# Chunked delta rule: inverses four chunks at a time, and TensorE's recurrence matmuls in a new order

**Profile.** One profiled execution on the slowest core, in us unless ns is written; L12 is line 12 of the kernel. 1 busy time (PEld: TensorE's weight loads), 2 busy tenths in 40 slices (PEclk: granted clock), 3 DMA queues, 4 the chain that ended last, 5 costly groups with the idle time before them and its releaser, 6 DMA issues. The chain is left out here.

```text
span 5563.4 us, 69977 instructions
## 1 busy us (share of the span) xinstructions
PE 3961.8 (71%) x22220; PEld 2320.7 (42%) x22220; DVE 2686.6 (48%) x3946; ACT 1849.5 (33%) x3142; POOL 1776.3 (32%) x2443
## 2 busy tenths in 40 slices
PE   3665997565538505599999999999999842038898
PEld 2235886532427403244444444444444322015454
DVE  3636210177310053566666666666667555951111
ACT  0301221111101102266666666666666600000111
POOL 0000000022020200266666666666666600000343
PEclk7856665576569858799999999999999965569999
DMA  4033224821144354776666676666666431020443
GB/s 131 30 120 87 73 60 97 253 71 46 47 162 151 109 177 154 240 230 213 212 215 212 209 220 212 214 216 207 210 215 216 150 95 61 0 72 31 112 112 79
DMA packets 550366, 795.76 MB, mean 143 GB/s; under 512 B 101857, under 2 KB 444542, under 8 KB 545675
## 3 DMA queue, kind: packets, MB, share of 16 engines
q1 hardware_dynamic: 507785, 715.51, 40.5%
q10 hardware_dynamic: 26914, 51.12, 3.5%
q0 software_dynamic: 15360, 25.00, 2.1%
HBM read 451.33 MB, written 339.53 MB: 142 GB/s over the span
## 5 line engine op out<-in xcount | busy, mean ns | idle before, releaser
L2083 ACT ACTIVATE att_PT<-att_ps 128x512 f32<-128x512 f32 x2048 | 1178.0, 596 | 682.8 <-PE att_ps L2026 641.4
L2026 PE MATMUL att_ps<-att_Q,att_K 105*128 105x512 bf16 (+7 forms) x2048 | 697.5, 348 | 138.5 <-ACT att_PT L2083 105.4
L2133 DVE TENSOR_REDUCE att_mh<-att_ps 128x1 f32<-128x768 f32 (+6 forms) x832 | 525.6, 657 | 385.0 <-PE att_ps L2005 377.4
L2005 PE MATMUL att_ps<-att_K,att_Q 111*128 111x512 bf16 (+7 forms) x2752 | 677.7, 329 | 0.2 <-DVE att_mh L2136 0.2
L2127 DVE TENSOR_REDUCE att_mh<-att_ps 128x1 f32<-128x1024 f32 x448 | 547.6, 1222 | 265.0 <-PE att_ps L2005 264.3
L2035 PE MATMUL att_ps<-att_PT,att_V 128*32 128x512 f32 x4096 | 557.8, 617 | 0.8 <-ACT att_PT L2083 0.8
L2227 POOL TENSOR_TENSOR att_stage<-att_stage,att_one 128x256 f32<-128x256 f32 x512 | 314.2, 614 | 570.4 <-ACT att_stage L2099 549.6
L2026 PEld LDWEIGHTS att_ps<-att_Q,att_K 105*128 105x128 bf16 (+1 forms) x2048 | 202.6, 99 | 637.5 <-ACT att_PT L2083 534.4
L2198 POOL TENSOR_TENSOR att_near<-att_near,att_nm 128x384 f32<-128x384 f32 (+1 forms) x512 | 398.7, 800 | 0.0
L514 PE MATMUL moe_ps<-moe_xT,moe_win 128*128 128x256 f32 (+1 forms) x1024 | 345.4, 496 | 44.3 <-ACT moe_xT L538 44.3
L2099 ACT COPY att_stage<-att_ps 128x512 f32<-128x512 f32 x512 | 297.8, 582 | 47.4 <-PE att_ps L1980 47.2
(11 more groups left out here) (333 smaller groups left out, 5879.4 us busy)
## 6 DMA issues: line engine op xcount, KB each, us to landing
att_band<-att_sheared SPq DMA_DIRECT2D x512, 384.0 KB, 4.2
att_sheared<-att_stage SPq DMA_DIRECT2D x475, 384.0 KB, 3.0
moe_win<-in_l_w SPq DMA_DIRECT2D x32, 1024.0 KB, 5.3
att_sheared<-att_stage SPq DMA_DIRECT2D x37, 512.0 KB, 3.5
moe_wout<-in_l_w SPq DMA_DIRECT2D x16, 1024.0 KB, 8.5
att_Q<-q ACTq DMA_DIRECT2D x186, 64.0 KB, 3.8
att_K<-k ACTq DMA_DIRECT2D x186, 64.0 KB, 3.7
fir_band<-in_fir_bands ACTq DMA_DIRECT2D x16, 576.0 KB, 8.6
```

Source lines behind the costliest of these rows:

```text
L2005: mm = pe.matmul(bank[:, lo * P:hi * P], Q[b][0:rows, i * P:(i + 1) * P], K[b][0:rows, (j0 + lo) * P:(j0 + hi) * P], start=not adds, stop= ...
L2026: mm = pe.matmul(bank[:, lo * P:hi * P], K[p][0:rows, j * P:(j + 1) * P], Q[p][0:rows, (4 * q + lo) * P:(4 * q + hi) * P], start=True, sto ...
L2083: act.activation(PT[:, n % PTS, :], ps[:, 4 + n % 2, :], ACT.Exp, scale=SCALE).then_inc(sem["pt"], 1)
L2133: v.reduce_max(mh[:, i, at:at + 1], cols_of(x, y), AX.X)
```

**Old kernel.**

| | before |
|---|---|
| median of three runs (lowest, highest) | 5563.5 us (5563.13, 5568.7) |
| the profiled execution: time, span | 5565.2 us, 5563.4 us |
| mean granted TensorE clock over the span | 0.813 |
| busy shares of the span, PE / DVE / ACT / POOL | 71% / 48% / 33% / 32% |
| first `A` of the delta rule on VectorE | at 381.1 us |
| first `pm` on TensorE (start of the recurrence) | at 499.0 us |
| TensorE busy from 605 to 893 us (288 us) | 283.4 us, granted clock 0.65 |

**Task.**

```python
def _delta_rule(q, k, v, beta):          # CHUNK = 32 in the reference
    q = _l2norm(q); k = _l2norm(k)
    v = v * beta[..., None]; kb = k * beta[..., None]
    ...                                  # split into chunks
    A = jnp.where(tril_strict, kb @ jnp.swapaxes(k, -1, -2), 0.0)
    inv = solve_triangular(eye + A, jnp.broadcast_to(eye, A.shape), lower=True)
    u = inv @ v
    w = inv @ kb
    def step(S, xs):
        q_i, k_i, u_i, w_i = xs
        attn = jnp.where(tril, q_i @ jnp.swapaxes(k_i, -1, -2), 0.0)
        u_adj = u_i - w_i @ S
        o_i = q_i @ S + attn @ u_adj
        S = S + jnp.swapaxes(k_i, -1, -2) @ u_adj
        return (S, o_i)
    S, o = jax.lax.scan(step, S0, (qs, ks, us, ws))
```

**Modification.** Inverses are taken in four rounds of four chunks; `A` and `Tb` hold eight chunks in place of sixteen, and the blocks of a round lie one to a partition. Only the first four chunks' products stand ahead of the first substitution; chunks 4 to 7 follow before the recurrence, and the products of chunk t+8 are made in slot t. The substitution of the next round stands in two slots of every four (0 and 1, 4 and 5, 8 and 9). `A` is scaled in one instruction per chunk, without the mask. In a slot, TensorE now runs all output matmuls on new values, then all state matmuls on new values, then `turns`, `z2`, `key_query`, `x2` and `key_products`, and at the end all state matmuls on the old state and all output matmuls on it. State and output share the banks 6 and 7; scores move to banks 4 and 5, and transposes to 2 and 3. ScalarE copies the output in the next slot, behind `WU`. The first loads of two chunks and three constants go to ScalarE's queue.

```diff
-    C, U, HC = S // P, B * H0, S // P // 2
-    Q4, BLK = 32, 32 * 32
+    C, U = S // P, B * H0
+    Q4, BLK, PER = 32, 32 * 32, 4
+    KEPT = 2 * PER
     V_STORES = 16 * B * (1 + P // 32)
-    ROUNDS = (0, 2, HC, HC + 2, C)
-    AHEAD_A, SUBST_SLOTS = 11, 5
...
+        A = ph.sb("A", [P, KEPT, U, P])
+        X, T = ([ph.sb(f"{s}{i}", [P, BLK]) for i in range(2)] for s in ("X", "T"))
+        outer = ph.sb("outer", [P, 16 * 16])
+        Tb = ph.sb("Tb", [P, KEPT, U, 64])
...
+                def load_key(c):
+                    if c >= 4:
+                        sp.wait_ge(sem["kk_prod"], c - 3)
+                    load(kf[c % 4], kT_d, c, k_first[c % 4])
+
+                def load_eye(x):
+                    sp.dma_start(T[x % 2][:], a["eye32"].broadcast_to([P, BLK])).then_inc(eye_in[x], 16)
...
-                for c in range(C):
-                    if c + 3 < C:
-                        sp.wait_ge(sem["kk_prod"], c + 1)
-                        load(kf[c % 3], kT_d, c + 3, k_first[c % 3])
-                    if c < 3:
-                        load_all(c)
-                    if c == HC:
-                        diagonals_in(0)
-                    if c == AHEAD_A:
-                        inverses(0)
+                for c in range(PER):
+                    load_key(c)
+                load_eye(0)
+                for c in range(PER):
+                    diagonals_out(c)
+                diagonals_in(0)
+                for c in range(PER, KEPT):
+                    load_key(c)
+                load_eye(1)
+                load_all(2)
+                inverses(0)
+                store_v(0)
+                store_v(1)
+                for c in range(PER, KEPT):
                     diagonals_out(c)
                 diagonals_in(1)
-                store_v(0)
-                store_v(1)
+                for c in range(KEPT, KEPT + 2):
+                    load_key(c)
                 for c in range(C):
-                    if c == 5:
-                        inverses(1)
+                    x, at = divmod(c, PER)
+                    if at == 0 and x and x + 1 < C // PER:
+                        diagonals_in(x + 1)
                     if c + 3 < C:
                         sp.wait_ge(sem["vtok_ready"], c + 1)
                         sp.wait_ge(sem["pm_ready"], c + 1)
                         load_all(c + 3)
+                    if c + KEPT < C:
+                        diagonals_out(c + KEPT)
+                    if c + KEPT + 2 < C:
+                        load_key(c + KEPT + 2)
+                    if at == 1 and x + 1 < C // PER:
+                        inverses(x + 1)
+                    if c + 2 < C:
+                        store_v(c + 2)
                     sp.wait_ge(sem["o_ready"], c + 1)
...
                 def key_products(c):
...
+                    k, bank = kf[c % 4], 2 if c >= KEPT else 6 * (c % 2)
                     for u, i, po in units:
                         kk = k[po:po + DK, i // KT, i % KT]
-                        mm = pe.matmul(by_head(6 * (c % 2), u), kk, kk, start=True, stop=True)
+                        mm = pe.matmul(by_head(bank, u), kk, kk, start=True, stop=True)
                     mm.then_inc(sem["kk_prod"], 1)
 
                 def key_query(c):
+                    pe.wait_ge(qkv_in[c % 3], 16 * 3 * B * (c // 3 + 1))
+                    if c >= 2:
+                        pe.wait_ge(sem["pm_ready"], c - 1)
+                    elif c:
+                        pe.wait_ge(sem["attn_ready"], c)
...
+                def turns(c):
                     pe.wait_ge(qkv_in[c % 3], 16 * 3 * B * (c // 3 + 1))
                     if c >= 2:
                         pe.wait_ge(sem["wu_ready"], c - 1)
                     elif c:
-                        pe.wait_ge(sem["attn_ready"], c)
...
-                    for bank, t, done in ((4, k_in, "k_turned"), (5, v_in, "v_turned")):
+                    for bank, t, done in ((2, k_in, "k_turned"), (3, v_in, "v_turned")):
...
-                    pe.wait_ge(sem["attn_ready"], min(t + 2, C))
+                    if t:
+                        pe.wait_ge(sem["A_ready"], min(t + KEPT, C))
                     for u, i, po in units:
                         mm = pe.matmul(quad(2, u), TT[t % 2][:, u], RV[t % 2][:, u], start=True, stop=True)
                     mm.then_inc(sem["wu_prod"], 1)
...
                     pe.wait_ge(sem["wu_ready"], t + 1)
                     if t:
                         pe.wait_ge(sem["S_ready"], t)
-                    pe.wait_ge(sem["ktok_ready"], min(t + 2, C))
-                    pe.wait_ge(sem["vtok_ready"], min(t + 2, C))
+                    pe.wait_ge(sem["ktok_ready"], t + 1)
+                    pe.wait_ge(sem["attn_ready"], min(t + 2, C))
                     for u, i, po in units:
                         at = (i % 2) * (P + DK)
                         mm = pe.matmul(ps[po:po + DK, 4 + i // 2, at:at + P + DK], wu[:, u, 0:DK], ak[:, u], start=True, stop=True)
                     mm.then_inc(sem["pm_prod"], 1)
+                    if t:
+                        pe.wait_ge(sem["o_ready"], t)
+                    for u, i, po in units:
+                        pe.matmul(by_head(6, u, DK), ak[:, u, 0:P], wu[:, u, DK:], start=(i == 0 or not t), stop=not t)
+                    for u, i, po in units:
+                        mm = pe.matmul(state(u), ak[:, u, P:], wu[:, u, DK:], start=not t, stop=not t)
+                    if not t:
+                        mm.then_inc(sem["o_prod"], 1)
+                    if t + 2 < C:
+                        turns(t + 2)
                     if not last:
                         z2(t + 1)
                     if t + 2 < C:
                         key_query(t + 2)
                     if not last:
                         x2(t + 1)
+                    if t + KEPT < C:
+                        key_products(t + KEPT)
                     pe.wait_ge(sem["pm_ready"], t + 1)
-                    for u, i, po in units:
-                        out = state(po, po + DK)[:, i // 2, i % 2]
-                        mm = pe.matmul(out, ak[:, u, P:], wu[:, u, DK:], start=True, stop=not t)
-                        if t:
-                            mm = pe.matmul(out, IM[po:po + DK, i], old[po:po + DK, i], start=False, stop=True)
-                    mm.then_inc(sem["s_prod"], 1)
                     if t:
-                        pe.wait_ge(sem["o_ready"], t)
-                    for u, i, po in units:
-                        out = by_head(6, u, DK)
-                        mm = pe.matmul(out, ak[:, u, 0:P], wu[:, u, DK:], start=True, stop=not t)
-                        if t:
-                            mm = pe.matmul(out, QeT[po:po + DK, i], old[po:po + DK, i], start=False, stop=True)
-                    mm.then_inc(sem["o_prod"], 1)
-                    if t + 2 < C:
-                        turns(t + 2)
+                        for u, i, po in units:
+                            pe.matmul(state(u), IM[po:po + DK, i], old[po:po + DK, i], start=False, stop=False)
+                        for u, i, po in units:
+                            mm = pe.matmul(by_head(6, u, DK), QeT[po:po + DK, i], old[po:po + DK, i], start=False, stop=i == U // 2 - 1)
+                        mm.then_inc(sem["o_prod"], 1)
...
                     act.copy(WU[:], banks_of(2)).then_inc(sem["wu_ready"], 1)
+                    if t:
+                        output(t - 1)
                     if not last:
                         x1_out(t + 1)
+                    if t + 2 < C:
+                        tokens(t + 2)
+                    if not last:
                         z2_out(t + 1)
                         x2_out(t + 1)
-                    act.wait_ge(sem["o_prod"], t + 1)
-                    if t >= 2:
-                        act.wait_ge(stored[t % 2], 16 * B * (t // 2))
-                    act.copy(heads_of(O[t % 2][:]), ps[:, 6:8, 0:U // 2 * DK].rearrange("p a (s d) -> p a s d", d=DK)).then_inc(sem["o_ready"], 1)
-                    if t + 2 < C:
-                        tokens(t + 2)
+                output(C - 1)
...
-                def keep_lower(c):
+                def by_beta(c):
+                    bank = 2 if c >= KEPT else 6 * (c % 2)
                     v.wait_ge(sem["kk_prod"], c + 1)
-                    for u in range(U):
-                        v.scalar_tensor_tensor(A[:, c, u], by_head(6 * (c % 2), u), beta[:, c, u:u + 1], lower[:], ALU.mult, ALU.mult).then_inc(sem["A_ready"], 1)
+                    if c >= KEPT:
+                        v.wait_ge(sem["z2_prod"], c - KEPT + 1)
+                        v.wait_ge(x_out[(c - KEPT) // PER], 16 * 4 * PER)
+                    scale = heads_of(beta[:, c, :].unsqueeze(2)).broadcast_to([P, 2, U // 2, P])
+                    v.tensor_tensor(heads_of(A[:, c % KEPT]), ps[:, bank:bank + 2, :].rearrange("p a (s c) -> p a s c", c=P), scale, ALU.mult).then_inc(sem["A_ready"], 1)
 
                 def attn(c):
```

(115 more changed lines are left out.)

61 lines of the change are left out of this document (25 added, 36 removed).

**Predicted.** The prediction took TensorE to bound the delta rule's recurrence. Its terms, -133 (slots) + 8 (key products) - 37 (start) + 24 (stalls) = -138 us, gave 5425 us, with a range of 5380 to 5480.

**After the run.** The kernel now needs 2.4% less time.

The changed kernel takes 5428.9 us (median of 4 runs, 5422.5 to 5437.1) against 5563.3 us before: a ratio of 0.9759, 95% interval 0.974 to 0.9778. The profiled execution has a span of 5421.4 us, 142.0 us less.

The account below looks back on a forecast made before the run.

Parts of the forecast that it names:

- Alternation is dear, a group cheap: State and output matmuls of a slot: 14.1 us alternating, 2 x 2.6 = 5.2 us if each kind is grouped.
- The strongest case against a gain: State and output stages: accumulating onto old results is the price, 14.1 us stay, six 12 us stalls; 5606 us; slower 0.03.
- Saving of a plain slot: State and output stages of the recurrence: 8.9 us less in each of 15 slots, 133 us in all.
- key products: Products of eight chunks move into the recurrence's slots: 1 us each, 8 us back.
- Stall of the substitutions: Six slots holding substitutions of 12 chunks, two transfers around them: 4 us of stall each, 24 us back.
- Start: Ahead of the recurrence: products from 46 to perhaps 20 us, first substitution from 36 to 25; some 37 us less.
- the 15 slots: Slots of the recurrence after the first: the two stages take 8.9 us less in each, 133 us in all.

**Why the prediction was right in its sum, and where its terms missed.**

The kernel became faster by 2.4% (5563.3 to 5428.9 us; 5425 us had been forecast). The main cause is the grouping of TensorE's recurrence matmuls by their number of contraction rows. In the old order each matmul of 128 rows, on the new values, is followed by one of 64 rows, on the old state; in the new order all of one kind run before the other. With this one edit alone in the old kernel it took 5391.0 us (ratio 0.969, interval 0.9652 to 0.9728); with the whole change but the old alternating order it took 5573.2 us (ratio 1.0021, 1.0 to 1.0042).

- **Alternation is dear, a group cheap: right.** The forecast read this from the first slot of the old kernel, which has no old state: its state matmuls took 0.6 us in a group and its output matmuls under 2.0 us, where a usual slot took 4.2 and 9.9 us for twice as many. In the changed kernel the four groups take 0.61 us (state, new values), 1.93 us (output, new values), 0.67 us (state, old state) and 1.05 us (output, old state). The Trainium skill, "TensorEngine Tiling (Array Packing)", Key Properties, names a mechanism for this: changing the tiling mode, unlike changing only the tile, drains TensorE. The runs agree: alternating 128-row with 64-row matmuls, one state matmul took 0.26 us at a granted clock of 0.96, against 0.08 us in a group, so by this estimate a change cost about 0.18 us; and within a group of 64-row matmuls, where partitions 0 to 63 alternate with 64 to 127, one took 0.08 us all the same. With the 64-row weights padded with zeros to 128 rows, the same alternating order took 4.8 us for both stages. With each partner one matmul later but still of 64 rows, they took 12.7 us.
- **Not the price of accumulating: right.** The strongest case against a gain was that the price belonged to accumulating onto old results. The grouped old-state matmuls accumulate too, at 0.08 us each for the state, and the run with partners one apart kept its price though nothing accumulated straight behind a first write.
- **Saving of a plain slot: mis-sized.** For a slot without substitution or key products 8.9 us were forecast, from the state and the output stage alone; the slot fell from 26.6 to 14.0 us, 12.6 us. The stages gave 9.8 us. The other 2.8 us come from matmuls that did not change: transposes, `z1` and `WU`, which stood behind the output stage, took 6.6 us at a granted clock of 0.50 and take 3.6 us at 1.00. Of the 9.8 us, too, some belong to the clock: in a slot that still ran at 0.50 the two output groups took 3.6 + 2.0 = 5.6 us, against 3.0 us at 1.00 and 9.9 us for the alternating stage at 0.50; so of the 6.9 us that the output stage gave, 4.3 us are the order and 2.6 us the clock. The clock came back with the grouping: with the alternating order put back, the changed kernel's slot again ran at 0.64. The forecast priced matmuls at what they took and left the clock out.
- **Stall of the substitutions: mis-sized.** 4 us for each of six slots were forecast, 24 us. From the first `IM` to the last, 14 intervals of 14.05 us, the last at its 11.5 us, and 1.1 us for each of eight key products (1 us had been forecast) would be 217 us; they took 288.0 us, so 71 us went to stalls and to the low clock behind them. In one such slot VectorE idled for 10.8 us until blocks had come back from DRAM (their read was issued 3.7 us before it went on), TensorE then stood for 7.1 us behind `QeT`, and the next slot ran at a clock of 0.50. Reading the blocks back earlier won 15 us of the stage. Some 11.5 us of the 71 lie in two slots that hold no substitution at all (19.1 and 22.7 us, at clocks of 0.84 and 0.65).
- **Start: right in size.** 37 us were forecast; the first `IM` came 41.4 us earlier, counted from the end of the stage ahead. The substitution took 23 us where 25 us had been estimated.
- **End: counted among the 15 slots.** The stages of the last chunk stand behind the last `IM`; from there to the next stage 10.3 us were saved.
- **Rest: not forecast.** All that stands behind the delta rule, untouched, took 14.7 us more in this profile (the attention stage alone 14.9 us more), and the total fell by 142.0 us where the delta rule had become 156.7 us shorter by its end. Such a shift in untouched stages is of the size in which runs of the kernel before differ (5544.8 to 5589.1 us in 13 runs).

That the total came out within 4 us of the forecast is luck in part. From the first `IM` to the next stage the forecast was a saving of 133 us less 8 us for key products and 24 us for stalls, 101 us; in the same terms 193.6 us less 8.8 us and 71.0 us were measured, 113.8 us. So the slots gave some 60 us more than forecast and the stalls took 47 us more, two misses that nearly cancel, and most of what they and the start left over was lost again behind the delta rule.

So the rounds of four chunks, the earlier start and the new order in the slot were worth next to nothing without the grouping: with the old alternation the delta rule ended 4.0 us earlier, and the total did not fall. With the grouping alone the delta rule ended at 738.0 us, with the whole change at 755.1 us: the start came 41 us earlier, but from the first `IM` to the last it took 288.0 us in place of 229.4 us. A plain slot took 13.7 us with the groups at their old place in the slot and 14.0 us in the new order.

**What to carry to other kernels.**

Look for matmuls of different row counts that alternate on TensorE, and put them in groups of one count; where the order has to stay, pad the shorter weights with zeros (4.8 us here against 4.3 us in groups and 14.3 us in alternation). The first pass of a loop, which here lacked one of the two kinds, showed the price of a group in a trace that was already there. When the output stage came out of the half clock, the matmuls behind it got faster too (6.6 to 3.6 us); and work put into a loop's slots ahead of what the next engine waits for cost its wait and the clock behind it.

**What the runs showed of the hardware.**

- With 128-row matmuls between them, zero-padded matmuls of 128 rows were faster than matmuls of 64 rows: 4.8 us for the state and the output stage at a granted clock of 1.00, against 14.3 us at clocks of 0.91 and 0.50, with twice the rows in half of the matmuls.
- In the kernel before TensorE is shown 98% busy (26.2 of 26.6 us) at a mean granted clock of 0.68: in the alternating output stage it was busy throughout and the clock was 0.50 (1.2 GHz), while in a grouped slot, 94% busy, it was 1.00 (2.4 GHz). A high busy share did not mean a high clock here. The Trainium skill, "TensorE: Matmul & The Clock Gate", Part 1, says that a gate sets the clock by how busy the array has been recently. The slots behind a stop agree (0.50 behind one of 7.1 us); the busy share of the profile alone would not have shown the low clock of the alternating stage.
